# Two-layer adjacency message passing on one core: another order of the last two phases' blocks, row steps with places of their own, and the degree scaling moved into VectorE's add

## The diff under test

The list of blocks after phase 1 is reordered; the two accumulator tables are changed with it. `step` replaces `due` for the steps of phases 2 and 3: each step has its own place (units after the row's end), and for a pair (place, distance) its parts are that many units apart. The next-to-last row of phase 3 has a table of its own. ScalarE's in-place scaling of the phase 3 message by the inverse degree (`scale_msg`) is gone; `add_x1` multiplies and adds per 128-column tile on VectorE, in two halves of four tiles.

```diff
-BY_ROW_ENDS += [(2, 2, 2), (2, 1, 6), (2, 2, 3), (2, 1, 7)] + [(2, 2, J) for J in range(4, 8)]
-BY_ROW_ENDS += [(3, 0, 0)] + [(2, 3, J) for J in range(3, 8)]
-BY_ROW_ENDS += [(3, 1, 0), (3, 0, 1)] + [(2, 4, J) for J in range(4, 8)]
-BY_ROW_ENDS += [(3, 1, 1), (3, 0, 2), (3, 1, 2)] + [(2, 5, J) for J in range(5, 8)]
-BY_ROW_ENDS += [(3, 0, 3), (3, 1, 3), (2, 6, 6), (3, 0, 4), (3, 1, 4), (2, 6, 7)]
-BY_ROW_ENDS += [(3, 2, 0), (3, 2, 1), (3, 2, 2), (3, 0, 5), (3, 1, 5), (2, 7, 7)]
-BY_ROW_ENDS += [(3, 2, J) for J in range(3, 6)] + [(3, 0, 6), (3, 1, 6), (3, 2, 6)]
-BY_ROW_ENDS += [(3, 3, 0), (3, 3, 1), (3, 3, 2), (3, 0, 7)] + [(3, 3, J) for J in range(3, 7)] + [(3, 1, 7)]
-BY_ROW_ENDS += [(3, 4, J) for J in range(4)] + [(3, 2, 7)]
-BY_ROW_ENDS += [(3, 4, 4), (3, 4, 5), (3, 4, 6), (3, 5, 0), (3, 3, 7)]
-BY_ROW_ENDS += [(3, 5, J) for J in range(1, 5)] + [(3, 4, 7), (3, 5, 5), (3, 5, 6)]
-BY_ROW_ENDS += [(3, 6, J) for J in range(3)] + [(3, 5, 7)] + [(3, 6, J) for J in range(3, 8)]
-BY_ROW_ENDS += [(3, 7, J) for J in range(8)]
+BY_ROW_ENDS += [(2, 2, 2), (2, 2, 3), (2, 2, 4), (2, 2, 5), (2, 1, 6), (2, 1, 7)]
+BY_ROW_ENDS += [(2, 3, 3), (2, 3, 4), (2, 3, 5), (2, 3, 6), (2, 2, 6), (2, 2, 7)]
+BY_ROW_ENDS += [(3, 0, 0), (2, 4, 4), (2, 4, 5), (2, 4, 6), (2, 3, 7), (3, 0, 1)]
+BY_ROW_ENDS += [(3, 1, 0), (3, 1, 1), (2, 5, 5), (2, 5, 6), (2, 4, 7), (3, 0, 2)]
+BY_ROW_ENDS += [(3, 1, 2), (2, 6, 6), (3, 0, 3), (2, 5, 7)]
+BY_ROW_ENDS += [(3, 1, 3), (3, 2, 0), (3, 2, 1), (3, 2, 2), (3, 0, 4), (2, 6, 7)]
+BY_ROW_ENDS += [(3, 1, 4), (3, 2, 3), (3, 2, 4), (2, 7, 7), (3, 0, 5)]
+BY_ROW_ENDS += [(3, 1, 5), (3, 2, 5), (3, 3, 0), (3, 3, 1), (3, 3, 2)]
+BY_ROW_ENDS += [(3, 0, 6), (3, 1, 6), (3, 2, 6), (3, 3, 3), (3, 0, 7)]
+BY_ROW_ENDS += [(3, 3, 4), (3, 3, 5), (3, 4, 0), (3, 4, 1), (3, 1, 7)]
+BY_ROW_ENDS += [(3, 3, 6), (3, 4, 2), (3, 4, 3), (3, 4, 4), (3, 2, 7)]
+BY_ROW_ENDS += [(3, 4, 5), (3, 4, 6), (3, 5, 0), (3, 5, 1), (3, 3, 7)]
+BY_ROW_ENDS += [(3, 5, 2), (3, 5, 3), (3, 5, 4), (3, 6, 0), (3, 4, 7)]
+BY_ROW_ENDS += [(3, 5, 5), (3, 5, 6), (3, 6, 1), (3, 6, 2), (3, 5, 7)]
+BY_ROW_ENDS += [(3, 6, J) for J in range(3, 8)] + [(3, 7, J) for J in range(8)]
...
-        ACC = {2: (0, 1, 2, 3, 2, 3, 2, 2), 3: (0, 1, 3, 2, 0, 1, 3, 2)}
-        SUMMED_FOR = {(2, 4): 3, (2, 5): 4, (2, 6): 5, (2, 7): 7, (3, 0): 1, (3, 1): 2, (3, 2): 6, (3, 3): 8}
+        ACC = {2: (0, 1, 2, 3, 1, 3, 1, 1), 3: (0, 2, 3, 1, 0, 2, 3, 1)}
+        SUMMED_FOR = {(2, 4): 2, (2, 5): 4, (2, 6): 5, (2, 7): 7, (3, 0): 1, (3, 1): 3, (3, 2): 6, (3, 3): 8}
...
-        SQUARED, MOVE = 6, 10
-        SCALE_MSG, ADD = 22, {2: 22, 3: 26}
-        STATS = {kind: (at + 1, at + 2) for kind, at in ADD.items()}
-        MOMENTS = {kind: last + 1 for kind, (_, last) in STATS.items()}
-        SHIFT = {kind: at + 11 for kind, at in MOMENTS.items()}
-        NORM = {kind: at + 9 for kind, at in SHIFT.items()}
-        ROUND, LOWER = NORM[2] + 5, NORM[2] + 6
-        STORE = NORM[3] + 16
+
+
+        STEPS = {2: dict(square=6, move=(14, 5), add=32, stats=(33, 2), moments=37, shift=50, norm=(56, 4), round=64,
+                         lower=65),
+                 3: dict(square=6, move=(13, 5), add=(33, 2), stats=(37, 2), moments=41, shift=55, norm=(73, 5),
+                         store=90),
+                 LAST - 1: dict(square=6, move=(12, 4), add=(27, 2), stats=(31, 1), moments=33, shift=47, norm=(54, 4),
+                                store=81)}
+
+        def step(phase, n, name, part=0):
+
+            for table in (2,) if phase == 2 else (3, LAST - 1):
+                at = STEPS[table][name]
+                I = due(phase, n, at[0] + part * at[1] if type(at) is tuple else at + part)
+                if I is not None and (phase == 2 or (table == LAST - 1) == (I == LAST - 1)):
+                    return I
+            return None
...
-                c = due(3, n, STORE)
+                c = step(3, n, "store")
...
-            def scale_msg(c, tiles):
-                act.wait_ge(deg_step, 6)
-                act.wait_ge(moved, norm_no(3, c) + 1)
-                for t in tiles:
-                    mine = msgs[c % 2][:, t * P:(t + 1) * P]
-                    at = c * UNITS + t
-                    done = act.activation(mine, mine, ACT.Copy, scale=inv_deg[:, at:at + 1])
-                return done
...
-                    r = due(2, n, MOVE + k // SQUARES * 3)
+                    r = step(2, n, "move", k // SQUARES)
...
-                    r = due(3, n, MOVE + k // SQUARES * 3)
+                    r = step(3, n, "move", k // SQUARES)
...
-                r = due(3, n, SCALE_MSG)
-                if r is not None:
-                    scale_msg(r, range(HALF))
-                r = due(3, n, SCALE_MSG + 2)
-                if r is not None:
-                    scale_msg(r, range(HALF, UNITS)).then_inc(msg_scaled, 1)
-                for kind, after in NORM.items():
-                    r = due(kind, n, after)
+                for kind in (2, 3):
+                    r = step(kind, n, "norm")
                     if r is not None:
                         norm_rows(norm_no(kind, r), range(HALF))
-                    r = due(kind, n, after + 3)
+                    r = step(kind, n, "norm", 1)
                     if r is not None:
                         norm_rows(norm_no(kind, r), range(HALF, UNITS)).then_inc(normed, 1)
-                r = due(2, n, ROUND)
+                r = step(2, n, "round")
...
-            def add_x1(c):
-                dve.wait_ge(msg_scaled, c + 1)
-                mine = chunk_of(below, c)
-                dve.tensor_tensor(mine, msgs[c % 2], mine, ALU.add).then_inc(summed, 1)
+            def add_x1(c, tiles):
+                dve.wait_ge(moved, norm_no(3, c) + 1)
+                for t in tiles:
+                    at = c * UNITS + t
+                    done = dve.scalar_tensor_tensor(out=rows_of(c)[:, t, :], in0=msgs[c % 2][:, t * P:(t + 1) * P],
+                                                    scalar=inv_deg[:, at:at + 1], in1=rows_of(c)[:, t, :],
+                                                    op0=ALU.mult, op1=ALU.add)
+                return done
...
-                r = due(2, n, ADD[2])
+                r = step(2, n, "add")
                 if r is not None:
                     add_below(r)
-                r = due(3, n, ADD[3])
+                r = step(3, n, "add")
                 if r is not None:
-                    add_x1(r)
+                    add_x1(r, range(HALF))
+                r = step(3, n, "add", 1)
+                if r is not None:
+                    add_x1(r, range(HALF, UNITS)).then_inc(summed, 1)
                 for kind in (2, 3):
-                    r = due(kind, n, STATS[kind][0])
+                    r = step(kind, n, "stats")
                     if r is not None:
                         statistics(norm_no(kind, r), range(HALF))
-                    r = due(kind, n, STATS[kind][1])
+                    r = step(kind, n, "stats", 1)
                     if r is not None:
                         statistics(norm_no(kind, r), range(HALF, UNITS)).then_inc(stats_ready, 1)
-                    r = due(kind, n, MOMENTS[kind])
+                    r = step(kind, n, "moments")
                     if r is not None:
                         moments(norm_no(kind, r))
-                    r = due(kind, n, MOMENTS[kind] + 1)
+                    r = step(kind, n, "moments", 1)
                     if r is not None:
                         spread(norm_no(kind, r))
-                    r = due(kind, n, MOMENTS[kind] + 2)
+                    r = step(kind, n, "moments", 2)
                     if r is not None:
                         variance(norm_no(kind, r))
-                    r = due(kind, n, SHIFT[kind])
+                    r = step(kind, n, "shift")
                     if r is not None:
                         shifts(norm_no(kind, r))
-                r = due(2, n, LOWER)
+                r = step(2, n, "lower")
```

More of the change, by code:

```diff
@@ L285, in build @@
         moved = sem("moved")
-        msg_scaled = sem("msg_scaled")
         summed = sem("summed")
@@ L500, in _ @@
                     keep_side(r)
-                if due(2, n, SQUARED) == 0:
+                if step(2, n, "square") == 0:
                     keep_first()
@@ L723, in _ @@
                 for kind in (2, 3):
-                    r = due(kind, n, SQUARED)
+                    r = step(kind, n, "square")
                     if r is not None:
                         square(kind, r)
-                r = due(2, n, ADD[2])
+                r = step(2, n, "add")
                 if r is not None:
                     add_below(r)
-                r = due(3, n, ADD[3])
+                r = step(3, n, "add")
                 if r is not None:
-                    add_x1(r)
+                    add_x1(r, range(HALF))
+                r = step(3, n, "add", 1)
+                if r is not None:
```

(15 more changed lines are left out.)

## What the kernel has to compute

```python
xw = x @ weight
Vxw = adj @ xw
scale = jnp.sum(d_list * filt * d_list, axis=0)
x1 = _layernorm(x + adj @ (scale[:, None] * Vxw) + bias)
msg = jnp.matmul(adj.T, x1)
inv_deg = 1.0 / adj.sum(axis=0)      # 0 where infinite
out = _layernorm(x1 + msg * inv_deg[:, None])
```

## Baseline

| | before |
|---|---|
| time, median of 3 (lowest to highest), us | 2143.44 (2142.69 to 2143.67) |
| the profiled execution's own time, us | 2143.13 |
| its span, us | 2141.1 |
| TensorE busy, us (share of the span) | 2117.0 (99%) |
| VectorE busy, us | 1733.4 (81%) |
| ScalarE busy, us | 1678.8 (78%) |
| GpSimd busy, us | 177.2 (8%) |
| DMA, mean over the span | 326 GB/s |
| granted TensorE clock | 0.998 |

### One profiled run, no edit

One profiled execution on the slowest core, in us unless ns is written; L12 is line 12 of the kernel. 1 busy time (PEld: TensorE's weight loads), 2 busy tenths in 40 slices (PEclk: granted clock), 3 DMA queues, 4 the chain that ended last, 5 costly groups with the idle time before them and its releaser, 6 DMA issues.

```text
span 2141.1 us, 26122 instructions
## 1 busy us (share of the span) xinstructions
PE 2117.0 (99%) x9352; PEld 1744.0 (81%) x9352; DVE 1733.4 (81%) x1805; ACT 1678.8 (78%) x2549; POOL 177.2 (8%) x24
## 2 busy tenths in 40 slices
PE   8999999999999999999999999999999999999998
PEld 6888888888888888888888877888888888777886
DVE  7988787767675765776759889999999888888987
ACT  7887777776574754866658988989988889999996
POOL 0000000000000000000000222220122022222012
PEclk9999999999999999999999999999999999999999
DMA  9999787887776766788879999999999999999996
GB/s 386 409 409 371 254 312 249 281 292 235 264 258 207 239 219 196 260 277 270 274 242 387 387 370 351 384 389 386 387 388 381 391 386 392 381 380 380 398 391 240
DMA packets 199537, 698.78 MB, mean 326 GB/s; under 512 B 20720, under 2 KB 38512, under 8 KB 192368
## 3 DMA queue, kind: packets, MB, share of 16 engines
q1 hardware_dynamic: 198832, 696.86, 89.7%
q10 hardware_dynamic: 576, 0.26, 0.0%
HBM read 692.85 MB, written 4.19 MB: 326 GB/s over the span
## 4 chain that ended last, share of the span: by engine, by line
PE 90%; issue 3%; DVE 3%; ACT 2%; POOL 1%; DMA 0%; SPq 0%; POOLq 0%; ACTq 0%; DVEq 0%
PE acc L811 90%; DVE raw_r L709 2%; ACT hi L491 1%; POOL rstd L400 1%; PE acc L780 1%; DVE stats L619 0%; DMA raw<-AT 0%; ACT feats L456 0%; ACT w_hi L465 0%; DVE below L614 0%; PE acc L865 0%; ACT below L471 0%; DVE below L609 0%; PE acc L868 0%; DVE turn L602 0%
## 5 line engine op out<-in xcount | busy, mean ns | idle before, releaser
L709 DVE TENSOR_TENSOR raw_r<-raw,hi 128x1024 fp32r<-128x1024 f32 x1312 | 1530.2, 1219 | 198.9 <-ACT hi L491 116.6
L491 ACT ACTIVATE hi<-raw 128x1024 fp32r<-128x1024 f32 x800 | 808.6, 1053 | 137.4 <-PE acc L811 53.6
L488 ACT ACTIVATE hi<-raw 128x1024 fp32r<-128x1024 f32 x512 | 535.5, 1049 | 53.4 <-DMA raw<-AT 34.2
L811 PE MATMUL acc<-raw_r,feats_r 128*128 128x512 f32 x1704 | 528.0, 391 | 4.5 <-DVE raw_r L709 4.4
L811 PE MATMUL acc<-hi,feats_r 128*128 128x512 f32 x1704 | 525.3, 389 | 2.0 <-ACT hi L491 2.0
L811 PE MATMUL acc<-hi,y_r 128*128 128x512 f32 x1704 | 525.0, 389 | 0.0
L811 PE MATMUL acc<-hi,w_hi_r 128*128 128x512 f32 x1360 | 393.9, 391 | 8.9 <-ACT hi L488 8.9
L811 PE MATMUL acc<-raw_r,w_hi_r 128*128 128x512 f32 x1360 | 392.4, 390 | 0.0
L811 PE MATMUL acc<-hi,w_lo_r 128*128 128x512 f32 x1360 | 392.3, 390 | 0.0
L811 PEld LDWEIGHTS acc<-raw_r,feats_r 128*128 128x128 f32 x1704 | 317.0, 188 | 80.6 <-DVE raw_r L709 16.8
L811 PEld LDWEIGHTS acc<-hi,feats_r 128*128 128x128 f32 x1704 | 319.6, 188 | 69.5 <-ACT hi L491 2.8
(11 more groups left out here) (72 smaller groups left out, 389.9 us busy)
## 6 DMA issues: line engine op xcount, KB each, us to landing
raw<-AT SPq DMA_DIRECT2D x690, 512.0 KB, 5.0
raw<-A SPq DMA_DIRECT2D x512, 512.0 KB, 5.3
raw<-AT SPq DMA_DIRECT2D x55, 1024.0 KB, 10.5
feats<-x SPq DMA_DIRECT2D x16, 256.0 KB, 10.7
out<-below SPq DMA_DIRECT2D x7, 512.0 KB, 6.5
below<-x SPq DMA_DIRECT2D x1, 512.0 KB, 7.2
out<-below SPq DMA_DIRECT2D x2, 256.0 KB, 2.3
below<-d ACTq DMA_DIRECT2D x1, 96.0 KB, 4.4
```

The costliest lines, as they stand in the source:

```text
L488: act.activation(slot(hi, n, HI_RING), slot(raw, n, RAW_RING), ACT.Copy, accum_out=deg_parts[:, unit.row, at:at + 1]).then_inc(hi_ready, 1)
L491: act.activation(slot(hi, n, HI_RING), slot(raw, n, RAW_RING), ACT.Copy).then_inc(hi_ready, 1)
L709: dve.tensor_tensor(slot(lo, n, RAW_RING), slot(raw, n, RAW_RING), slot(hi, n, HI_RING).bitcast(F32), ALU.subtract).then_inc(lo_ready, 1)
L811: done = pe.matmul(acc[into][:, h, :], w, tile[:, h * BANK:(h + 1) * BANK], start=start, stop=False, skip_group_check=True)
```

## Expected

The prediction took TensorE's matmul pace (0.2266 us each) as the bound, with 12.0 us lost where it falls behind. About 10 us were expected back: 2143.4 - 10 = 2133.5 us, range 2130 to 2139 us.

## Timing with the edit

The kernel now needs 0.68% less time.

| | before | after |
|---|---|---|
| time, median, us | 2143.22 (2142.69 to 2143.67, 4 runs) | 2128.86 (2127.86 to 2129.04, 4 runs) |
| ratio to before | | 0.9932, 95% interval 0.9915 to 0.9949 |
| profiled execution: time and span, us | 2143.13, 2141.1 | 2127.86, 2125.9 |
| TensorE, VectorE, ScalarE busy, us | 2117.0, 1733.4, 1678.8 | 2109.0, 1738.8, 1664.0 |

The kernel became 14.4 us faster. In the kernel after, L814 is the matmul that was L811, L493 the rounding that was L491, L473 the normalisation that was L471, and L611 the new add.

What follows compares the result with a forecast made beforehand.

Steps and rivals of the forecast that it cites:

- TensorE sets the end, and only its lost matmuls can be won: From 1310 to 1820 us TensorE runs without a gap, 0.2266 us a matmul, unchanged afterwards; only where it falls behind can be won.
- 12.0 us are lost before: TensorE's loss against its pace: about 4.6 us from 1270 to 1310 us and about 7.4 us from 1820 to 2100 us.
- about 10 of them come back: Of the 12.0 us TensorE lost, about 10 were expected back; the start, the pace and the tail stay.
- VectorE pays 1.1 us a row and can hide it: Phase 3's add grows from 1.2 to 2.3 us; rows end mostly 40 units apart, so the added 1.1 us fits in between.
- ScalarE's lead gains by the scaling taken away and by moves four or five units apart: ScalarE loses about 2.5 us of scaling in each of seven rows; its moves stand four or five units apart instead of three.
- neither the scaling nor the add lay on the path: Neither lay on the path for its own length; what counts is that ScalarE and VectorE keep their lead.
- the new order makes room: In the new order phase 3's rows end mostly five blocks (40 units) apart, so VectorE's added 1.1 us fits in between.
- wait for a late x1 row: Slower case: a phase 3 block waits for an x1 row finished 14 units later; about 2150 us; slower by over 0.2%: 0.06.

## Review

### Why the prediction came out too small

The kernel took 2128.86 us; the forecast was 2133.5 us, 2130 to 2139. Direction and place were right, the size was not: 14.4 us came back where 10 were expected.

**The main cause of the gain is where the steps stand.** TensorE can only go on while ScalarE and VectorE are ahead of it with rounded tiles and remainders; that is their lead. ScalarE's batches for one row (the four moves) and those for the row before (its normalisation) had been put at overlapping places, so ScalarE fell behind TensorE and VectorE had no lead left for its add and statistics. In one such crowded stretch (a pile), from 1869 to 1897 us, ScalarE rounded 15 tiles in 28.1 us where TensorE's pace wants 20.7 tiles; with the new places it rounded 20 in 26.4 us where 19.4 are wanted. Moving only phase 3's normalisation, from 49 to 73 units after the row's end, with the store that follows it, made the kernel before 6.9 us faster (2136.80 against 2143.73 us). All places and VectorE's scaling with the old order gave 2129.44 us, 14.2 us less than the kernel before beside it (2143.64 us). Neither the new order nor the moved scaling is thus needed for most of the gain; the places without both of them were not run.

**Step: TensorE sets the end, and only its lost matmuls can be won.** Right. The matmul count in the stretch from 1300 to 1820 us hardly changed (2295 and 2296), and after the change the stretches from 1120 to 1300 and from 1820 to 2085 us have nearly the same pace, 0.2261 and 0.2263 us from matmul to matmul.

**Step: 12.0 us are lost before.** Too small; this is the first term that failed. The sum had taken 1270 to 1310 and 1820 to 2100 us. It left out 1240 to 1260 us, where TensorE started 82 matmuls before and 90 after, 1.8 us; there too rows end four blocks apart. The two whole stretches lacked 31 and 34 matmuls, 14.7 us. The other 0.9 us is in the pace taken (0.2266 us, where the kernel after shows 0.2261 and 0.2263) and the edges of the stretches. Busy time alone would have shown 6.5 us. The Trainium skill, page "Perfetto Trace Analysis", section "Identifying the Most-Contended Engine", calls matmul busy time a poor measure of how close a kernel is to its bound, and the trace agrees: 3.4 + 3.1 us of missing busy time stood for 14.7 us of missing matmuls.

**Step: about 10 of them come back.** Too small as well, and with no row behind the 2 us held back. None of the loss was left: after the change TensorE had no wait from 1120 to 2085 us, and all three stretches have the undisturbed pace. A pile spread in part gives back a part (29 of 34 late matmuls with the normalisation alone moved); with all the new places nothing was lost. Had this step said "all", the sum would have been 2131.4 us, with the measured time 2.5 us below it; that rest belongs to the step above.

**Step: VectorE pays 1.1 us a row and can hide it.** Right in both. The tile-wise add took 11.3/5 = 2.3 us a row in place of 6.1/5 = 1.2 us (five rows, 1820 to 2085 us), and no matmul waited for it. The Trainium skill, page "VectorE: DVE Perf Modes", section on the TRN2 errata, says that the fixed cost is paid by every instruction and that many small tiles therefore cost more than one large tile; the doubled time of the add in eight tiles agrees, though it is also another instruction, one that multiplies and adds.

**Step: ScalarE's lead gains by the scaling taken away and by moves four or five units apart.** The forecast did not name the step that mattered most, the normalisation of the row before, which had stood among the moves. The moves' distance was not tried alone. Taking the scaling away helped in the old places and brought nothing in the new ones. Alone in the kernel before it gave 2.4 us (2141.32 against 2143.73). Given back to ScalarE in the changed kernel it left the time at 2127.86 us (2127.58 to 2128.69), against 2128.86 (2127.86 to 2129.04) with VectorE scaling, so 2.5 us of ScalarE's work a row no longer cost anything. The forecast also said that neither the scaling nor the add lay on the path. In the old places both did for their own length where a row's steps crowd: the chain that ended last passes through the second half of a scaling at 1895.99 us (1.27 us) and an add at 1900.60 us (1.14 us).

**Step: the new order makes room.** Half right. The order alone brought the early 31 matmuls back, but lost 24 others (9 of them in a new pile near 1615 us, where two phase 2 rows end four blocks apart), and gave 1.9 us (2141.88). With the new places it is worth about half a microsecond (2129.44 against 2128.86, about as much as the kernel before differed between two sets of runs); the trace shows what it saves: the old order then makes TensorE wait 1.2 us for the first x1 rows, which it needs 64 units after their row's end and gets at 65. The forecast's wait for a late x1 row was real for the old order, and the new one avoids it.

The three parts alone gave 2.4 us (scaling), 1.9 us (order) and 6.9 us (one of the moved steps). They do not add as parts of the 14.4 us: order and the moved step together gave 11.4 us (2132.28 against 2143.64 us). Places other than that one were not tried alone.

**A wait that the forecast left out.** In the kernel before, VectorE waited 1.5 us in each row for GpSimd's power. It kept these waits when only the normalisation was moved, and 29 of the 34 late matmuls came back all the same; it kept them with only the new order too, where no early matmul was lost. So the wait alone does not hold TensorE up. In the kernel after it is gone from 1820 to 2085 us; whether it had a share in the last 5 late matmuls is not shown.

### What to carry to other kernels

When helpers run ahead of the engine that sets the end, count over a row's period how many tiles they deliver against how many it takes, with the steps of the row before included; a step of the previous row that falls among this row's steps is the first to move, and a mere change of its place may be worth more than taking work away. Measure a loss by instruction counts over whole stretches against the pace of an undisturbed one, since modelled busy time showed 6.5 us where 14.7 were lost, and take whole stretches into the sum, not only the largest gaps. When finishing times are moved later, check them against the order's first need: one unit too late was a wait of 1.2 us.

### What the runs showed of the hardware

The undisturbed pace with operands that were rounded to fp32r, 512 columns each, is 520/2296 = 0.2265 us from matmul to matmul at a granted clock of 1.00 (2.4 GHz). The Trainium skill, page "TensorE: Matmul & The Clock Gate", section "Wait — 56ns, not 53.3ns?", gives N divided by 2.4 GHz plus about 2.5 ns for back-to-back matmuls, 215.7 ns for 512 columns. Here it is 5% more, and the measurement decides. No run shows where the rest comes from.

VectorE's 1024-column remainder took 1219 ns on the mean in the kernel before and in the kernel after. The Trainium skill, page "VectorE: DVE Perf Modes", section on the TRN2 errata, has (N + 151)/0.96 ns for an fp32 `tensor_tensor` add; worked out for 1024 columns that is an estimate of 1224 ns, and the trace agrees.

GpSimd's power of a 128 x 8 tile took 11.6 us each time in the kernel before, but from 2.6 to 15.0 us in the kernel after, with the same instruction and operands. VectorE's timeline beside it shows what goes with the length. Two of them, GpSimd (POOL) and then VectorE:

```profile
1350.54 9.37 POOL L411 TENSOR_TENSOR rstd<-var,minus_half 128x8 f32<-128x8 f32 x1 [53.61 <-DVE var L638]
1406.11 13.91 POOL L411 TENSOR_TENSOR rstd<-var,minus_half 128x8 f32<-128x8 f32 x1 [46.19 <-DVE var L638]
```
```profile
1350.39 8.03 DVE L709 TENSOR_TENSOR raw_r<-raw,hi 128x1024 fp32r<-128x1024 f32 x7
1358.34 1.24 DVE L598 STREAM_TRANSPOSE w_lo<-acc 128x1024 f32<-128x1024 f32 x1
1405.95 12.57 DVE L709 TENSOR_TENSOR raw_r<-raw,hi 128x1024 fp32r<-128x1024 f32 x11
```

The first power ended at 1359.91 us, 1.5 us after the last of seven remainders without a break (1358.42); the second at 1420.02 us, 1.5 us after the last of eleven (1418.52). It is so for all 15 powers of this size in the kernel before, each behind nine remainders, and for 14 of the 15 in the kernel after, behind 3, 7, 11 or 12; the other one, of 2.6 us, ended while remainders ran. So the recorded length followed VectorE's run of subtractions, and a power of 128 x 4, with no such run beside it, took 1.0 us. When the run was broken by a transpose, VectorE did not wait; when the shift itself came next, it waited 1.5 us. A later place for the shift therefore only helps if VectorE does something other than remainders in between. Spans on GpSimd are rough, and the traces show this link in time, not its cause. No matmul waited for a power directly, but in the kernel before the chain that ended last passes through one of them, from 1252.34 to 1263.98 us.
